# Two graph layers on eight cores: the supports moved into the attention, the last features turned before their scaling, maxima broadcast by products

### What does this kernel compute?

```python
def _layernorm(x, axis=-1, eps=1e-05):
    m = jnp.mean(x, axis=axis, keepdims=True)
    v = jnp.var(x, axis=axis, keepdims=True)
    return (x - m) / jnp.sqrt(v + eps)

def _L0_gnn_ref(x, adj, W, attn_src, attn_dst):        # x (4096, 128), adj (4096, 4096)
    h = x @ W.T
    scores = (h * attn_src).sum(-1)[None, :] + (h * attn_dst).sum(-1)[:, None]
    mask = (adj > 0).astype(h.dtype)
    s = jnp.where(scores > 0, scores, 0.2 * scores) * mask
    e = jnp.exp(s - jnp.max(s, axis=1, keepdims=True)) * mask
    w = e / (jnp.sum(e, axis=1, keepdims=True) + 1e-08)
    return jax.nn.elu(w @ h)

def _gat_head(h, node_adj, edge_adj, W, a):
    hW = h @ W
    hp = (node_adj > 0).astype(hW.dtype) @ hW
    hm = (node_adj < 0).astype(hW.dtype) @ hW
    e_plus = jax.nn.leaky_relu(jnp.concatenate([hp, hm], axis=1) @ a, 0.2)[:, 0]
    e_minus = jax.nn.leaky_relu(jnp.concatenate([hm, hp], axis=1) @ a, 0.2)[:, 0]
    att = jnp.where(edge_adj > 0, e_plus[None, :], -9e15)
    att = jnp.where(edge_adj < 0, e_minus[None, :], att)
    return jax.nn.softmax(att, axis=1) * edge_adj @ hW

def _L1_gnn_ref(h, node_adj, edge_adj, ...):           # both are adj, 0 or 1
    node_adj_norm, edge_adj_norm = (without its diagonal, dn and de)
    edge_output = _gru_cell(node_adj_norm @ h, h, edge weights)
    edge_support = mean of 3 _gat_head(h, node_adj_norm, edge_adj_norm, gat_W[i], gat_a[i])
    node_output = _gru_cell(edge_support, h, node weights)
    return de[:, None] * edge_output + dn[:, None] * node_output

h = jnp.maximum(_layernorm(x), 0.0)
x = x + _L0_gnn_ref(h, adj, ...)
h = jnp.maximum(_layernorm(x), 0.0)
x = x + _L1_gnn_ref(h, adj, adj, ...)
```

### What was edited?

Seven things are done together.

- The supports: of the 32, two instead of eleven stand ahead of the last sums, none instead of two behind them, four instead of five behind the row factors, and nineteen instead of five among the attention's units.
- The last pass: its drains, elus, counts and turns of the pass before stand earlier; its own features are centred with the mean alone (five tiles on VectorE, three on ScalarE), turned and multiplied with the score vectors, and the scores and the features are scaled by `rstd` afterwards.
- The last sums are taken bank by bank (`score_sums(..., of=(b,))`), each with its own semaphore step, and so are the products that place the scores.
- The maximum over partitions, for the first layer's sources and for the three heads, is had by a product of the maxima broadcast with the identity, and one reduction on every partition.
- The first `low_part` is done behind the first of the four products of unit 0, `whole_part(2)` behind the fourth.
- The halves `xh` and the features `full` are laid out with the four tiles of a unit innermost, so that TensorE's moving operand is read at a stride of four f16 elements; the factor column is written once for all units by VectorE, and GpSimd's 24 copies are gone.
- Three more units have one tile clamped by VectorE, and the loads and stores of SyncE's queue are put in another order.

```diff
@@ -188,12 +187,14 @@
         NU = H * GU
+        FEWER = (0, 1, GU - 1, GU + 2, GU + 6)
+
         def act_tiles(n):
-            return Q if n > 1 else 3
+            return Q - (n in FEWER)
         def act_tiles_before(n):
-            return Q * n - min(n, 2)
+            return Q * n - sum(k < n for k in FEWER)
         G_R, G_Z, G_H, G_I = 4, 5, 6, 7
@@ -318,6 +320,18 @@
             return banks[:, 2 * (o % 2):2 * (o % 2) + 2, 0:2 * F1].rearrange("p b (i f) -> p b i f", f=F1)
+        def drains_at(c):
+            return (3, 7, 11) if c == C1 - 1 else (3, 8, 13)
+
+        def elus_at(c):
+            return (6, 10, 14) if c == C1 - 1 else (6, 11, 16)
+
+        def ahead(c):
+
+            return 2 if c == C1 - 1 else 0
+
+        OVER_ACT, OVER_DVE = (0, 1, 4), (2, 3, 5, 6, 7)
+
         @block.sync
@@ -453,27 +469,13 @@
                 pool.dma_start(m16[:, rows, :], own[:, rows, :]).then_inc(wide_in[k], 16)
-            def factor_column(n):
-
-                o, r = divmod(n, GU)
-                if n >= FB:
-                    pool.wait_ge(low_ready, n - FB + 1)
-                pool.tensor_copy(full[:, n % FB, :, F], g_all[:, o, unit_rows(n)]).then_inc(column_ready, 1)
-
             def high_part(n):
                 o, r = divmod(n, GU)
-                pool.wait_ge(column_ready, n + 1)
                 pool.wait_ge(full_ready, n + 1)
-                pool.dma_start(xh[:, 0, o, unit_rows(n), :], full[:, n % FB, :, :]).then_inc(half_in[n % FB], 16)
-
-            pool.wait_ge(g_ready, 1)
-            pool.wait_ge(h1_stored, 16 * C1)
-            for n in range(FB):
-                factor_column(n)
+                pool.dma_start(xh[:, 0, o, r, 0:F, :], full[:, n % FB, :, :]).then_inc(half_in[n % FB], 16)
+
             for n in range(2, NU):
                 high_part(n)
-                if n + 2 >= FB and n + 2 < NU:
-                    factor_column(n + 2)
             pool.wait_ge(t_ready, 1)
@@ -572,13 +572,13 @@
                     act.wait_ge(h1_ready, c * Q2 + (half + 1) * Q)
+                if c == C1 - 1:
+                    act.wait_ge(h1_stored, 16 * c)
                 act.activation(h2[:, rows, 0, :], h1_of[c][:, half * Q:(half + 1) * Q, :], ACT.Copy, scale=SPLIT)\
                     .then_inc(hi_ready, 1)
             def keep_turned(q):
                 act.wait_ge(ht_turned, q + 1)
-                if q == NG - 2:
-                    act.wait_ge(low_turned, q)
                 act.activation(turned_to(q), turn_bank(q), ACT.Copy).then_inc(ht_copied, 1)
@@ -621,12 +621,22 @@
                 elu(C1 - 1, b)
+            act.activation(warm[:, 0:1], b76[:, 0:1], ACT.Sqrt)
+            last = h1_of[C1 - 1]
+            act.wait_ge(c_mean, 1)
+            act.wait_ge(w_done, C1 * T)
+            for k in OVER_ACT:
+                t = (C1 - 1) * Q2 + k
+                act.activation(last[:, k, :], xg[:, k, :], ACT.Relu, bias=shift[:, t:t + 1]).then_inc(over_act, 1)
             root1(C1 - 1)
-
-            for k in range(Q):
-                norm1(C1 - 1, k)
             keep_turned(NG - 2)
             keep_turned(NG - 1)
+            act.wait_ge(c_norm, C1)
+            act.wait_ge(x1_over, 2)
+            act.wait_ge(over_act, 2)
+            for k in range(Q):
+                t = (C1 - 1) * Q2 + k
+                act.activation(last[:, k, :], last[:, k, :], ACT.Copy, scale=rstd[:, t:t + 1]).then_inc(h1_ready, 1)
             for half in range(2):
@@ -636,17 +646,16 @@
             act.activation(est[:, 0, :], bank[0], ACT.Copy).then_inc(est_act, 1)
+            act.wait_ge(d_in, 1)
+            act.activation(cols[:, :, S_COLS:S_COLS + H], d_all, ACT.Exp, bias=b76[:, 0:1], scale=1.0 / 16).then_inc(d_out, 1)
             act.wait_ge(g_in, 1)
             act.activation(g_all[:, :, :], g_all[:, :, :], ACT.Exp).then_inc(g_out, 1)
-            act.wait_ge(d_in, 1)
-            act.activation(cols[:, :, S_COLS:S_COLS + H], d_all, ACT.Exp, bias=b76[:, 0:1], scale=1.0 / 16).then_inc(d_out, 1)
             act.activation(warm[:, 2:3], b76[:, 0:1], ACT.Sigmoid)
             def high_part(n):
                 o, r = divmod(n, GU)
                 act.wait_ge(full_ready, n + 1)
-                act.wait_ge(column_ready, n + 1)
-                act.activation(xh[:, 0, o, unit_rows(n), :], full[:, n % FB, :, :], ACT.Copy).then_inc(half_ready, 1)
+                act.activation(xh[:, 0, o, r, 0:F, :], full[:, n % FB, :, :], ACT.Copy).then_inc(half_ready, 1)
             def weights(n):
@@ -783,18 +792,16 @@
             step.free(v.memset(hx[:, :, F:F1], 1.0))
-            v.wait_ge(max_turned, 1)
-            v.tensor_reduce(amax[0:1, 1:2], bank[1][0:1, P:2 * P], AX.X, ALU.max).then_inc(allmax, 1)
             by_group = ident[:, :].rearrange("p (g r) -> p g r", g=Q)
             step(v.tensor_tensor(sel[:, :, :], by_group[:, :, 0:H], by_group[:, :, H:2 * H], ALU.add))
             v.tensor_tensor(sel[:, :, :], sel[:, :, :], by_group[:, :, 2 * H:3 * H], ALU.add).then_inc(const_ready, 1)
             v.tensor_copy(identb[:, :], ident[:, :]).then_inc(const_ready, 1)
             v.tensor_scalar(off[:, :], ident[:, :], -1.0, 1.0, ALU.mult, ALU.add, saturate=False).then_inc(const_ready, 1)
             v.wait_ge(max_wide, 1)
-            step(v.tensor_copy(amax[:, 0:1], bank[1][:, 2 * P:2 * P + 1]))
-            v.tensor_scalar(rcol[:, :], a_dst, amax[:, 0:1], -100.0, ALU.add, ALU.max).then_inc(exp_in, 1)
-            v.tensor_scalar(t0, a_src, amax[:, 0:1], None, ALU.subtract).then_inc(exp_in, 1)
-            step(v.tensor_scalar(t1, a_dst, amax[:, 0:1], None, ALU.add))
+            step(v.tensor_reduce(amax[:, 1:2], bank[1][:, P:2 * P], AX.X, ALU.max))
+            v.tensor_scalar(rcol[:, :], a_dst, amax[:, 1:2], -100.0, ALU.add, ALU.max).then_inc(exp_in, 1)
+            v.tensor_scalar(t0, a_src, amax[:, 1:2], None, ALU.subtract).then_inc(exp_in, 1)
+            step(v.tensor_scalar(t1, a_dst, amax[:, 1:2], None, ALU.add))
             step(v.tensor_scalar(nes, t1, 0.8, 80.0, ALU.mult, ALU.add))
@@ -864,13 +871,17 @@
                 to = cols[:, tiles8(c), :]
+                if c == C1 - 1:
+                    v.wait_ge(c_norm, C1)
                 v.wait_ge(cols_clear, 1)
                 v.wait_ge(s_done, 2 * (c + 1))
                 if c < C1 - 1:
                     step(v.tensor_copy(ssum, by_part[:, :, 1, :]))
                     step(v.tensor_tensor(ssum, ssum, by_part[:, :, 2, :], ALU.add))
                     step(v.tensor_tensor(ssum, ssum, s, ALU.add))
-                    s = ssum
+                else:
+                    step(v.tensor_tensor(ssum, s, rstd[:, tiles8(c)].unsqueeze(2).to_broadcast([P, Q2, H]), ALU.mult))
+                s = ssum
                 step(v.tensor_copy(to[:, :, 0:H], s))
@@ -901,60 +912,69 @@
                                            ALU.add, ALU.mult).then_inc(w_done, 1)
-                    if c >= 2 and j == 20:
+                    if c >= 2 and j == (23 if c == C1 - 1 else 20):
                         score_parts(c - 2)
-                    if c and j in (3, 8, 13):
+                    if c and j in drains_at(c):
                         if j == 3:
                             v.wait_ge(mm_done, c * T)
-                        drain(c - 1, (j - 3) // 5)
-                    if c and j in (6, 11, 16):
-                        residual(c - 1, (j - 6) // 5)
-                    if c and j in (7, 12, 17):
-                        count1(c - 1, (j - 7) // 5)
-                    if c and j == 18:
+                        drain(c - 1, drains_at(c).index(j))
+                    if c and j in elus_at(c):
+                        residual(c - 1, elus_at(c).index(j))
+                    if c and j - 1 in elus_at(c):
+                        count1(c - 1, elus_at(c).index(j - 1))
+                    if c and j + ahead(c) == 18:
                         spread1(c - 1)
-                    if c and j == 22:
+                    if c and j + ahead(c) == 22:
                         scale1(c - 1)
                     if c == 0 and j == 20:
                         split_wa()
-                    if c and j == 29:
+                    if c and j + ahead(c) == 29:
                         low_of_turned(2 * (c - 1))
                     if c and j in (30, 31):
                         low(c - 1, j - 30)
                     if c >= 2 and j == 1:
                         low_of_turned(2 * (c - 2) + 1)
             low_of_turned(2 * (C1 - 2) + 1)
+            score_parts(C1 - 2)
             v.wait_ge(mm_done, C1 * T)
             for b in range(BANKS):
                 drain(C1 - 1, b)
             for b in range(BANKS):
                 residual(C1 - 1, b)
                 count1(C1 - 1, b)
-            spread1(C1 - 1)
-            scale1(C1 - 1)
-
-            last = h1_of[C1 - 1]
+            v.wait_ge(c_counted, Q2 * C1)
+            rows = tiles8(C1 - 1)
+            last, s, tmp = h1_of[C1 - 1], var[:, rows], std[:, rows]
```

(158 more changed lines are left out.)

14 lines of the change are left out of this document (5 added, 9 removed).

### Where does the old version spend its time?

One profiled execution on the slowest core, in us unless ns is written; L12 is line 12 of the kernel. 1 busy time (PEld: TensorE's weight loads), 2 busy tenths in 40 slices (PEclk: granted clock), 3 DMA queues, 4 the chain that ended last, 5 costly groups with the idle time before them and its releaser, 6 DMA issues.

```text
span 382.8 us, 8632 instructions; the slowest of 8 cores (376.5 to 382.8 us)
## 1 busy us (share of the span) xinstructions
PE 365.7 (96%) x3607; PEld 332.1 (87%) x3607; DVE 302.1 (79%) x531; ACT 278.4 (73%) x366; POOL 74.1 (19%) x98
## 2 busy tenths in 40 slices
PE   5989999999999999999999999999999995999987
PEld 3669999999999999999999999999465675797975
DVE  0786767867999777899977899976854978999944
ACT  1476766667678996778996887895451686999963
POOL 1051010002101010210002000002300484445510
PEclk9998999999999999999999999999999996999999
DMA  7989999999999999999999999421999222323200
GB/s 182 289 60 81 84 84 125 115 77 86 127 72 87 104 101 144 79 86 84 115 79 165 86 83 87 48 73 40 298 239 262 54 38 46 57 43 58 43 2 27
DMA packets 27526, 38.35 MB, mean 100 GB/s; under 512 B 4032, under 2 KB 16736, under 8 KB 27488
## 3 DMA queue, kind: packets, MB, share of 16 engines
q0 software_dynamic: 16048, 23.88, 64.5%
q1 hardware_dynamic: 11296, 13.79, 12.4%
q10 hardware_dynamic: 144, 0.13, 0.3%
HBM read 78.39 MB, written 2.38 MB: 211 GB/s over the span
## 4 chain that ended last, share of the span: by engine, by line
PE 78%; DVE 8%; ACT 5%; DMA 4%; issue 3%; SPq 1%; POOL 0%; DVEq 0%; ACTq 0%
PE banks L1205 56%; PE banks L1324 7%; PE banks L1225 4%; DMA xs<-in_x 3%; ACT mask L657 3%; PE banks L1238 2%; DVE w L901 2%; DVE mask L1013 1%; PE banks L1168 1%; PE banks L1151 1%; DMA mask<-full 1%; DVE stats L737 1%; DVE mask L999 1%; DVE oe L823 1%; PE banks L1279 1%
## 5 line engine op out<-in xcount | busy, mean ns | idle before, releaser
L1205 PE MATMUL banks<-hx,w 128*128 128x129 f32 x2048 | 231.4, 275 | 1.5 <-DVE w L901 1.5
L1205 PEld LDWEIGHTS banks<-hx,w 128*128 128x128 f32 x2048 | 229.7, 192 | 2.2 <-DVE w L901 2.1
L901 DVE SCALAR_TENSOR_TENSOR w<-rel,scal,mask 128x1024 f32<-128x1024 f32 x127 | 162.4, 1290 | 32.2 <-PE banks L1205 30.6
L604 ACT ACTIVATE rel<-rrow,scal 128x1024 f32<-128x1024 f32 x96 | 117.2, 1235 | 25.4 <-DVE w L901 25.1
L657 ACT ACTIVATE mask<-mask,late 128x512 int16<-128x512 bf16 x94 | 58.5, 711 | 6.5 <-DVE mask L1013 6.1
L1324 PEld LDWEIGHTS banks<-mask 128*128 128x128 bf16 x768 | 46.9, 101 | 11.4 <-issue 7.6
L1324 PE MATMUL banks<-mask 128*128 128x129 f16 x768 | 51.8, 227 | 4.8 <-ACT mask L657 4.6
L416 POOL DMA_DIRECT2D mask<-in_adj_b x31 | 22.1, 721 | 147.3 <-DMA mask<-in_adj_b 147.3
L604 ACT ACTIVATE rel<-banks,scal 128x1024 f32<-128x1024 f32 x31 | 37.2, 1204 | 14.7 <-DVE w L901 14.7
L1013 DVE TENSOR_TENSOR mask<-m,est 128x2048 bf16<-128x2048 bf16 x23 | 29.1, 1264 | 0.0
L461 POOL COPY full<-late 128x4 f32<-128x4 f32 x24 | 19.9, 838 | 27.5 <-DVE late L979 24.5
(11 more groups left out here) (239 smaller groups left out, 270.1 us busy)
## 6 DMA issues: line engine op xcount, KB each, us to landing
mask<-in_adj_b POOLq DMA_DIRECT2D x31, 512.0 KB, 56.4
m<-mask POOLq DMA_DIRECT2D x4, 1024.0 KB, 7.4
mask<-full POOLq DMA_DIRECT2D x22, 129.0 KB, 2.3
h<-in_x_t SPq DMA_DIRECT2D x4, 512.0 KB, 10.9
xs<-in_x SPq DMA_DIRECT2D x4, 512.0 KB, 11.7
xg<-in_x SPq DMA_DIRECT2D x4, 512.0 KB, 12.4
mask<-h_d SPq DMA_DIRECT2D x4, 512.0 KB, 7.4
rrow<-r_d SPq DMA_DIRECT2D x3, 512.0 KB, 12.2
```

Of the source, the lines that this page charges most:

```text
L604: act.activation(rel[:, k % 2, :], rrow[:, c % 2, :] if c else wide, ACT.Relu, bias=nes[:, j:j + 1], scale=es2[:, j:j + 1]).then_inc(rel_d ...
L901: v.scalar_tensor_tensor(w[:, k % SLW, :], rel[:, k % 2, :], es[:, j:j + 1], mask[:, c, j, :], ALU.add, ALU.mult).then_inc(w_done, 1)
L1205: last = pe.matmul(acc[c % 2][it // PER][:, at:at + F1], w[:, k % SLW, it * P:(it + 1) * P], hx[:, j, 0:F1], start=j == 0 and it % PER == ...
```

### How long did it take before?

| what | value |
|---|---|
| time, median of 3 runs | 381.73 us (381.03 to 382.82) |
| the profiled execution's own time | 384.6 us |
| its span on the slowest core (core 5) | 382.8 us |
| spans of the eight cores | 376.5 to 382.8 us |
| granted TensorE clock, mean by core | 0.987 (core 5) to 1.000 |
| busy on core 5: PE, DVE, ACT, POOL | 365.7, 302.1, 278.4, 74.1 us |
| chain of waits: share of PE, DVE, ACT, DMA | 78%, 8%, 5%, 4% |
| PE and its clock, 302.6 to 320.1 us | 13.29 of 17.50 us busy, clock 0.97 |
| PE and its clock, 320 to 330 us | 9.92 of 10 us busy, clock 0.71 |
| PE and its clock, 330 to 340 us | 10 of 10 us busy, clock 1.00 |

### Did it help?

The kernel now needs 10.4% more time.

The changed kernel takes 421.73 us (median of 5 runs, 421.63 to 422.07) against 381.73 us before: a ratio of 1.104, 95% interval 1.1018 to 1.1063. It is 40.0 us slower, where 7.7 us faster was forecast. The profiled execution's slowest core is now core 2, with a span of 419.8 us; the eight spans are 415.2 to 419.8 us, and the granted clock's mean is 0.991 to 1.000.

What follows compares the result with a forecast made beforehand. TensorE was taken to bound the kernel, almost without idle time over the first layer's 128 weight tiles. Savings of 4.5 + 1 + 0.5 + 2 = 8 us gave 374 us, range 370 to 380.

Steps and rivals of the forecast that it cites:

- TensorE's read of the moving halves at a stride: Attention: moving halves read at a stride of four f16 elements; named as a risk, with no saving counted.
- sum of 8 us saved: Whole kernel: 4.5 between the layers, 1 maxima, 0.5 head and 2 attention, giving 374 us.
- the strongest way to a slower kernel: Attention: if the stride makes each of 768 matmuls 15 ns slower, 11.5 us come back, 385 us; chance of slower 0.12.
- The stretch between the layers: Between the layers: eleven of thirteen supports leave, turns start near 8.8 us instead of 11; 4.5 us saved.
- the maxima: Maxima by products, with fewer supports before the exponentials: about 1 us saved.
- Fourteen more supports in the attention, partly hidden: Attention: 6.2 us more of TensorE, partly where ScalarE's clamps bound; set against 6.4 us gained, 2 us saved counted.
- the lower bound of the forecast: Whole kernel: only 3 us saved if the attention becomes bound by TensorE and gives back its share.
- The 6.28 us GpSimd copy: Attention: its removal ends TensorE's 3.90 us gap and some 2.5 us lost to the lowered clock; 6.4 us together.
- The 0.5 us counted for the kernel's head: Head of the kernel: 0.5 us saved.

### Why was the prediction wrong?

The main cause of the outcome is TensorE's strided read of the moving operand. The change lays four tiles side by side, so that a matmul takes every fourth f16 element, 8 bytes apart. That raises an attention matmul from 60 to 117.6 ns; there are 768, so TensorE needs 44 us more, and it becomes the only pace of the attention, which goes from 66.9 to 109.2 us. Of the 44 us, 36.3 reach the attention's length: before, the 768 matmuls with their waits for weights took 53.8 us instead of the 46 that 60 ns each make, and these waits are swallowed. The other 6 us of the loss are the 14 supports that were moved there. With this reading alone undone the kernel took 385.61 us instead of 421.73, and with this reading alone put into the old kernel that took 417.33 us instead of 382.1. With the whole layout undone the kernel took 379.28 us, 6.3 us less than with the reading alone undone. The likely cause of these 6.3 us is VectorE's write of `full`, whose neighbours now lie 16 bytes apart: 1075 to 1101 ns instead of 683, 24 times. No run changed this write alone.

Step by step:

- **TensorE's read of the moving halves at a stride: nothing in the sum of 8 us saved.** This is the step that failed. The forecast of 374 us took an attention matmul to cost what it had cost. The stride was named as the strongest way to a slower kernel, but at 15 ns a matmul and 385 us; the measured price is 57.6 ns, four times that. Nothing in the profile of before showed a strided moving operand of f16, so the price could not be read there, and it should have had a larger chance than 0.12 and its own bounds: with 768 matmuls on an engine that is busy nearly all of the time, a halved rate is worth more than everything else in the change.
- **VectorE's strided write.** It was not in the prediction at all. With TensorE reading neighbours and the rest of the layout left, the attention takes 72.8 us instead of 67.2, and VectorE sets its pace.
- **The stretch between the layers: 4.5 us from eleven fewer supports and from turns ahead of the scaling, 1 us from the maxima.** The mechanism held, the size did not reach the end of the stretch. The turns started 8.8 us after the last product, as forecast. With the layout put back the last sums ended 3.4 us earlier on seven of the eight cores (18.4 instead of 21.8 us behind it), against the 4.5 forecast, and on five of them the exponentials' sums began 4.9 us earlier, against 5.5. The first attention matmul came only 3.3 us earlier. The rest went into a new wait, TensorE's for the row factors: 0.8 to 2.0 us on seven of the eight cores with the layout put back, 3.4 us on the changed kernel's slowest. Ahead of them in VectorE's queue stand two `full` (1.3 us) and the two instructions that write the factor column (1.0 us), and on five of the cores the first `full` waited 0.3 to 1.0 us more for the features' way through HBM, whose loads stand behind six others in SyncE's queue.
- **Fourteen more supports in the attention, partly hidden: 2 us saved there.** They were partly hidden, but the 2 us did not come. With the layout put back the attention took 67.2 us, where the old kernel had 66.9 and the old kernel without GpSimd's copies 64.5. Against that last one the supports take 6.6 us more (9.1 against 2.5) and the attention's matmuls with their waits 3.9 us less (47.5 against 51.4), which gives the 2.7 us. TensorE was idle for only 1.3 to 1.5 us: this is the lower bound of the forecast, 3 us saved in all with the attention bound by TensorE, and VectorE was as full beside it. Moving them was still worth it: with nine of them taken back ahead of the last sums the kernel took 382.29 us instead of 379.28, as that stretch grew by 4.7 us and the attention was no shorter (67.3 us).
- **The 6.28 us GpSimd copy: 3.9 us of gap and 2.5 us of lowered clock.** The mechanism held and the size was off. With the copies alone gone the old kernel took 379.35 us, 0.6% less, and its attention 64.5 instead of 66.9 us. The term was read from core 5, the slowest, where the gap was 3.9 us and the clock lowest (0.987 over the span); six of the other seven had gaps of 2.4 to 2.6 us. What the lowered clock cost by itself was not separated from the gap.
- **The sum of the rest.** Without the layout the other parts give 2.8 us where 8 were forecast. Removing the copies alone gives 2.5. So the work on the supports, the turns and the maxima is close to nothing in sum: it wins 3.3 us ahead of the attention, and the attention is 2.7 us longer than in the old kernel without copies. With nineteen supports TensorE's own work fills those 67.2 us. With ten of them TensorE has room, and the attention is as long because the chain of the slowest core then goes through VectorE and the casting DMAs. Why that second path is longer than the 64.5 us, by the three further clamps on VectorE, by the order of the first unit or by where the ten supports stand, was not tried and stays open. The 0.5 us counted for the kernel's head cannot be told from the up to 5 us by which the cores differ there.

The Trainium skill, "SBUF — State Buffer", in its section "Door 1: The DMA port swizzle", says that accesses are at full bandwidth as long as a line of 16 bytes is hit at least twice, and gives as what one can stride for free four fp32 or eight bf16 elements. The runs disagree for TensorE's moving operand, and the measurement decides: f16 elements 8 bytes apart hit a line twice, and the matmul takes twice the time (117.6 ns against 60); 4 bytes apart it is within 1.6 ns of the contiguous one. They agree with the rule on hits for VectorE's f32 write at 16 bytes, which hits each line once and takes 57 to 61% longer, but not with the figure of four fp32.

### What carries over to other kernels?

A layout that makes a copy or a broadcast cheaper is paid by whoever reads it most often: count the readers first, and when a matmul's moving operand gets a stride, time that matmul alone before anything is built on it. Here the layout cost 36 us through TensorE's read and 6 us besides, and the same factor column written once into contiguous tiles kept the whole gain of the missing copies. Where the page shows the slowest core, read a gap on the other cores too before it enters a sum. And where work is moved into a stretch to hide it, count it against the idle time of every engine there: here the waits that it filled were 3.9 us of its 6.6.

### What did the runs show of the hardware?

- TensorE, 129 columns of f16 with a new 128x128 bf16 weight load for each matmul: 60 ns a matmul with elements 2 bytes apart, and 117.6 ns with 8 bytes, clock 1.00 in both. With 4 bytes the fastest 32 in a row take 58.5 ns each against 56.9, the records are as with 2 bytes (221 ns against 222), and the attention is as long (72.5 against 72.8 us).
- VectorE, 128x512 f32, contiguous reads: 683 ns with contiguous writes, 1075 to 1101 ns with writes 16 bytes apart.
- GpSimd, a copy of 4 elements a partition: 0.2 us at best and 6.28 us once on each of the eight cores, while VectorE ran its bf16 and f32 products without a pause. On each of the eight cores the long copy ended 0.05 us after VectorE fell idle (313.34 and 313.29 us on the slowest core), and the casting DMAs behind it in the same queue were issued from then on, three of them in a row on the slowest core, 0.5 us each.
